# One stream of thirty expert blocks, with the second batch's results stored compactly and scattered by units

## Chip, cores and metric

The kernel runs on one core of a Trainium2 chip. The metric is the device time of one execution in microseconds; the median of three runs of the kernel before is 662.0 us (661.87 to 662.85).

## What is computed

Two transformer-like layers work on an input of two batches with 2048 tokens of 128 features. The first layer is a chunked state-space scan and a mixture of eight small experts; it isn't touched. The second layer is an attention without softmax, a layer norm, a router that picks two of eight experts for each token, the experts, and a last layer norm. What the change touches, cut from the reference:

```
logits = x @ router_w.T                      # (tokens, 8); the top 2 experts get weights g
h = relu(x @ w1[e].T + b1[e])                # 128 -> 512
y = h @ w2[e].T + b2[e]                      # 512 -> 128
out = layernorm(x + g_first * y_first + g_second * y_second)
```

## The kernel before

**The expert stage.** Each token of a batch is written twice, once for each of its experts, into a sorted list in DRAM (`x_sorted`). The list is cut into blocks of 512 rows, and each expert's part is padded to whole blocks: 4096 rows of 2048 tokens make at most NBK = 15 blocks. Two batches are 30 blocks, n = 0 to 29. A block loads its 512 rows (`load_x`, L483) and its expert's weights in two halves (`load_up`, L494, and `load_down`, L504); the PE transposes the rows (`turn_x`), forms four hidden slices of 128 features (`up`, q = 4n + f) and multiplies them back (`down`); ACT rounds, applies the biases and takes the result out (`out_y`, L1260); the PE turns it (`turn_y`) and DVE weights it (`take_y`, L1593) into one of six buffers `ysb`. Each product is made of three matmuls of high and low parts, which DVE splits (L1640). The `up` of a slice runs LAG = 2 slices ahead of its `down`.

**Order.** Every engine runs its own list in order and waits on semaphores. `experts(b)` is a loop over the 15 blocks of one batch, on PE, ACT and DVE; it is called twice, and each call begins with two blocks' transposes and two slices of `up`, and ends with the last `turn_y` and `take_y`. SP issues all plain DMAs in one list (L531 to L552), POOL all indirect ones.

**Second batch's preparation.** Attention, router and sorting of batch 1 run inside the first 15 blocks. In the slices q = 2 to 9 the PE makes eight pairs of 128 tokens (`half`), ACT copies them into a ring of four (`keep`), DVE takes the statistics (`stats3`), POOL makes the factors (`norm3`, L1814), and DVE the logits and the normed rows (`logits3`, `norm3` at L1604). From slice QS = 13 on DVE does the 45 steps of `sorter_dve` in portions; with step 38 the positions are there, and POOL scatters the rows of batch 1 into the sorted list with 32 indirect DMAs (`scatter`, L1825). `ranks` is the sorter's part on the PE.

**Results.** A result of batch 0 is stored with its padding (`store_y`), and fetched by token with 32 gathers on POOL (`get_y`, L1845). A result of batch 1 is scattered straight from `ysb` to token order, padding rows to a dump behind it, with four indirect DMAs for each of 15 blocks (`put_y`, L1836); a buffer `ysb` comes free when the scatter of its block has landed (`kept`, L403, waited for in `take_y`). In POOL's list the 60 scatters of `put_y` and 24 of the 32 gathers alternate, four and three for each block from block 18 on; the other eight gathers stand at the end.

**Closing.** Each batch has four tiles of 512 tokens. `finish` (L1615, DVE) adds the two results to the token and takes statistics, `ln_pool` (L579) makes the factors, `ln_act` (L594) applies them, `store` writes the tile. Tiles 0, 1 and 2 are closed inside the stream (`SUM_AT`: DVE at blocks 22, 25, 27; ACT two blocks later), the tiles 4 to 7 and 3 after it. `back` (L516) loads the results of a tile of batch 1, and waits for all scatters.

Of the kernel before, what the change touches and what calls it, by code (L numbers as in the profile page):

```python
# [166 lines left out]
def build_kernel(nc, x, xT, W_inT, conv_w, conv_b, A_log, dt_bias, D_skip, W_outT, w_gate, WdT, bd,  # L167
                 Wu, bu, Wq, router_wT, w1T, w2T, bias, const, sel, pad, out, wd, cs_d, xs_d, ys_d):
    ctx = ExitStack()
    with ctx:  # L170
# [250 lines left out]
        def _(sp_):  # L421
# [109 lines left out]
            for b in range(NB):  # L531
                last = NBK * (b + 1)
                for n in range(NBK * b, last):
                    if n % NBK == 0:
                        load_x(n)
                        load_x(n + 1)
                    e = load_up(n)
                    if n + 2 < last:
                        load_x(n + 2)
                    if 3 <= n < NBK + 3:  # L540
                        store_y(n - 3)
                    load_down(n, e)
                    if n - 4 in SUM_AT and n < last - 1:
                        store(SUM_AT[n - 4])
            store(1)
            store(2)
# [229 lines left out]
        def _(pe):  # L776
# [283 lines left out]
            def experts(b):  # L1060
                first, last = NBK * FT * b, NBK * FT * (b + 1)
                turn_x(NBK * b)
                turn_x(NBK * b + 1)
                up(first)
                up(first + 1)
                for q in range(first, last):
# [908 lines left out]
```

## Time and profile before

| | us |
|---|---|
| median of the runs | 662.0 |
| profiled execution, its time | 662.99 |
| profiled execution, its span | 661.3 |
| PE, DVE, ACT, POOL busy in the span | 503.0, 420.8, 371.3, 323.9 |

The span runs from the first instruction to the last; the execution's time is 1.7 us longer. Busy shares are averages over the whole span, of which the expert stage is the part from about 361 us on. In that stage `out_y` runs once for each block, so its 30 instructions (L1266) are the clock of the stream; below, E n is the start of `out_y` of block n.

### The profile page before, as it was taken

Reading aid. Unit: us, or ns where it says so; the run is one execution under the profiler, and the core shown is the slowest. Engines: PE = TensorE matmul, PEld = TensorE weight load, DVE = VectorE, ACT = ScalarE, POOL = GpSimd, SP = SyncE. Lnnn points to the kernel's source line nnn. Section 1 sums busy time; section 2 is a strip of 40 time slices with the busy share of each in tenths; the row PEclk is TensorE's granted clock in tenths of the full one; section 3 lists DMA queues with packets and bytes.
Section 4 is the critical chain, followed back from the end, with each engine's and each line's share of the span. In section 5 each row is a group of like instructions: output and inputs, shape, how many; then the busy total and the mean of one; then the engine's idle time right before and its main releaser. Section 6 shows DMA issues by size and latency. Waiting matters only on the chain.

```text
span 661.3 us, 8906 instructions
## 1 busy us (share of the span) xinstructions
PE 503.0 (76%) x2551; PEld 398.4 (60%) x2551; DVE 420.8 (64%) x1202; ACT 371.3 (56%) x736; POOL 323.9 (49%) x410
## 2 busy tenths in 40 slices
PE   3665889898989898784765896899968996886500
PEld 1644667686868687563644674688747885664300
DVE  3929789887887886677221388766654664564333
ACT  3255565848484845550311475598965984765404
POOL 0233743536353535553873061377000677777774
PEclk9677799989898987796756798999998997897855
DMA  7033506151415050400112555499736785664252
GB/s 241 24 121 99 202 15 210 28 192 46 155 33 185 18 201 9 145 1 16 46 47 87 177 160 161 145 290 304 237 128 223 245 252 164 183 203 138 72 171 80
DMA packets 31904, 90.16 MB, mean 136 GB/s; under 512 B 6752, under 2 KB 7232, under 8 KB 30480
## 3 DMA queue, kind: packets, MB, share of 16 engines
q1 hardware_dynamic: 26864, 79.23, 36.9%
q0 software_dynamic: 4992, 10.36, 4.7%
q8 instruction: 21, 0.34, 0.2%
q14 instruction: 27, 0.22, 0.1%
HBM read 65.82 MB, written 30.82 MB: 146 GB/s over the span
## 4 chain that ended last, share of the span: by engine, by line
PE 41%; POOL 21%; DVE 14%; issue 14%; ACT 7%; DMA 2%; SPq 0%; DVEq 0%; POOLq 0%; ACTq 0%
POOL y_back L1842 9%; PE ps L933 5%; PE ps L415 4%; PE ps L417 3%; PE ps L416 3%; DVE acc L1381 3%; PE ps L839 3%; ACT x L598 2%; POOL xs L1855 2%; PE ps L871 2%; PE ps L1058 2%; POOL rstdln L590 2%; PE ps L860 2%; PE ps L1055 2%; PE ps L857 2%
## 5 line engine op out<-in xcount | busy, mean ns | idle before, releaser
L1833 POOL DMA_INDIRECT x_sorted<-x,pos x64 | 62.9, 983 | 51.8 <-DVE le L70 24.6
L1842 POOL DMA_INDIRECT y_back<-z,did x44 | 43.9, 999 | 64.5 <-DVE z L1601 51.8
L1640 DVE TENSOR_TENSOR x_lo<-acc,x_hi 128x512 fp32r<-128x512 f32 x60 | 41.2, 686 | 41.9 <-ACT x_hi L1287 41.9
L598 ACT ACTIVATE x<-x,shiftln,rstdln 128x128 f32<-128x128 f32 x80 | 32.8, 483 | 56.6 <-POOL shiftln L592 56.6
L1381 DVE SCALAR_TENSOR_TENSOR acc<-raw,convw_sb,acc 128x512 f32<-128x512 f32 x72 | 57.5, 801 | 6.5 <-ACT raw L1151 5.2
L415 PE MATMUL ps<-wst,stage 128*128 128x512 f32 x120 | 52.2, 435 | 0.0
L417 PE MATMUL ps<-wst,stage 128*128 128x512 f32 x120 | 49.5, 412 | 0.0
L416 PE MATMUL ps<-wst,stage 128*128 128x512 f32 x120 | 49.3, 411 | 0.0
L933 PE MATMUL ps<-Wu_sb,h 128*128 128x128 f32 x256 | 42.8, 318 | 4.9 <-DVE h L1495 4.9
L933 PEld LDWEIGHTS ps<-Wu_sb,h 128*128 128x128 f32 x256 | 37.4, 222 | 9.6 <-DVE h L1495 6.4
L1287 ACT ACTIVATE x_hi<-ps,bsel 128x512 fp32r<-128x512 f32 x60 | 42.4, 707 | 0.0
L1283 ACT ACTIVATE acc<-ps,bsel 128x512 f32<-128x512 f32 x60 | 42.0, 699 | 0.4 <-PE ps L417 0.4
L1283 ACT ACTIVATE raw<-ps,bsel 128x512 f32<-128x512 f32 x60 | 42.1, 702 | 0.0
L1266 ACT ACTIVATE rows<-ps,bsel 128x512 f32<-128x512 f32 x30 | 20.7, 690 | 34.8 <-PE ps L1058 34.8
L1215 ACT ACTIVATE h<-ps,bd_sb 128x512 f32<-128x512 f32 x32 | 21.9, 686 | 31.9 <-PE ps L417 31.8
L1793 POOL TENSOR_TENSOR z<-xs,z 128x512 f32<-128x512 f32 x16 | 23.4, 1465 | 30.0 <-DVE xs L1457 29.7
L415 PE MATMUL ps<-x_hi,Win_hi 128*128 128x512 f32 x40 | 23.5, 588 | 15.2 <-POOL x_lo L1751 10.7
L1055 PE MATMUL ps<-x_hi,stage 128*128 128x512 f32 x60 | 28.4, 474 | 8.2 <-issue 8.2
L1149 ACT ACTIVATE acc<-ps,convb_sb,convw_sb 128x512 f32<-128x512 f32 x24 | 18.5, 769 | 23.1 <-PE ps L417 23.0
L1258 ACT ACTIVATE wst<-ps 128x512 fp32r<-128x512 f32 x30 | 18.4, 612 | 23.0 <-PE ps L1013 23.0
L1803 POOL TENSOR_TENSOR x1T_lo<-x1T,x1T_hi 128x512 fp32r<-128x512 f32 x8 | 10.8, 1350 | 39.3 <-ACT x1T_hi L1209 39.3
L1590 DVE TENSOR_TENSOR wst<-ps,wst 128x512 fp32r<-128x512 f32 x30 | 20.6, 685 | 14.7 <-ACT wst L1258 14.6
(279 smaller groups left out, 1535.4 us busy)
## 6 DMA issues: line engine op xcount, KB each, us to landing
stage<-w_split SPq DMA_DIRECT2D x60, 512.0 KB, 4.9
w_split<-wst SPq DMA_DIRECT2D x8, 1024.0 KB, 10.2
xg<-x_sorted SPq DMA_DIRECT2D x30, 264.0 KB, 3.3
x_sorted<-in_pad SPq DMA_DIRECT2D x6, 1056.0 KB, 8.7
rows<-decay_rows SPq DMA_DIRECT2D x8, 512.0 KB, 4.9
y_back<-z SPq DMA_DIRECT2D x9, 256.0 KB, 3.2
wraw<-in_w1T SPq DMA_DIRECT2D x8, 256.0 KB, 9.0
wraw<-in_w2T SPq DMA_DIRECT2D x8, 256.0 KB, 9.5
```

Source lines behind the costliest of these rows:

```text
L415: pe.matmul(dst, a_hi, b_hi, start=start, stop=False)
L416: pe.matmul(dst, a_hi, b_lo, start=False, stop=False)
L417: return pe.matmul(dst, a_lo, b_hi, start=False, stop=stop)
L598: ins = nc.scalar.activation(x[:, c, :], x[:, c, :], ACT.Identity, scale=stats[k][t % len(stats[k])][2][:, c:c + 1], bias=shift[k][t % len ...
L933: pe.matmul(ps4[5][:, c, :], h0[:, m, q], Wu_sb[:, m, :], start=m == 0, stop=False)
L1055: pe.matmul(dst, st[:, 2, r], h1_hi[i], start=f == 0, stop=False)
L1283: S.activation(h1[q % RH], bank[:, :], ACT.Relu, bias=bsel[b][:, j, f:f + 1]).then_inc(s_relu, 1)
L1287: S.activation(h1_hi[q % RH], bank[:, :], ACT.Relu, bias=bsel[b][:, j, f:f + 1]).then_inc(s_hhi, 1)
L1381: s_tap.inc(V.scalar_tensor_tensor(out=a, in0=raw[:, i, k:k + TILE], scalar=convw_sb[:, i, k:k + 1], in1=a, op0=ALU.mult, op1=ALU.add))
L1640: V.tensor_tensor(h1_lo[i], h1[i], h1_hi[i].bitcast(F32), ALU.subtract).then_inc(s_hlo, 1)
L1833: L.indirect_dma_start(xs_d[b][:, :], bass.IndirectOffsetOnAxis(ap=pos[b][:, k, c:c + 1], axis=0), x3[b][:, c, :], None).then_inc(s_scat, 16)
L1842: L.indirect_dma_start(ys_d[b][:, :], bass.IndirectOffsetOnAxis(ap=did[n % RD][:, c:c + 1], axis=0), ysb[n % RY][:, c, :], None).then_inc( ...
```

## The change

The two calls of `experts(b)` become one loop over 30 blocks on PE, ACT and DVE, and SP's list likewise. The preparation of batch 1 is spread: the halves come at q = 2, 4, 5, 7, 8, 10, 11, 13, and the sorter starts at QS = 18, in other portions. Logits and normed rows of batch 1 move from DVE to POOL. A new `places` on DVE computes for each block of batch 1 its row in a list without padding; `store_c` stores block after block there (each overwrites the padding of the one before) with the token numbers beside it, `load_c` loads it back in eight units of 512 rows into buffers of their own, and `put_c` scatters a unit with four indirect DMAs. POOL's list is now in one piece: eight `norm3`, 32 scatters, 24 gathers, the factors of tile 0, 8 gathers, the factors of tiles 1 to 3, 32 scatters, the factors of tiles 4 to 7. Tiles 0 to 3 are closed in the stream, at blocks 18, 20, 22, 24.

```diff
-QS = QA + 13
+PREP = tuple(QA + 2 + (3 * i + 1) // 2 for i in range(NCHUNK // 4))
+QS = PREP[-1] + 5
...
-        ORDER = (0, 1, 2, 4, 5, 6, 7, 3)
+        ORDER = tuple(range(NT))
-        SUM_AT = {NBK + 7: 0, NBK + 10: 1, NBK + 12: 2}
+        SUM_AT = {NBK + 3: 0, NBK + 5: 1, NBK + 7: 2, NBK + 9: 3}
+        UNITS = 2 * T // BLK
+        SLIP = NBK - UNITS
...
-            return s_ysc[n % RY], 16 * CH * len(range(n, NBK - 1, -RY))
+            return s_cst, 32 * (n - NBK + 1)
...
+            def store_c(n):
+                j = n - NBK
+                if j == 0:
+                    sp_.wait_ge(s_off.sem, s_off.per)
+                o = sp_.value_load(place[0:1, j:j + 1], min_val=0, max_val=2 * T)
+                sp_.wait_ge(s_ysb, n + 1)
+                sp_.wait_ge(s_did, j + 1)
+                if j >= 1:
+                    sp_.wait_ge(s_cst, 32 * j)
+                sp_.dma_start(yc_d[bass.ds(o, BLK), :].rearrange("(p c) q -> p c q", c=CH), ysb[n % RY]).then_inc(s_cst, 16)
+                sp_.dma_start(dc_d[bass.ds(o, BLK), :].rearrange("(p c) q -> p (c q)", c=CH), did[n % RD][:]).then_inc(s_cst, 16)
+            def load_c(m):
+                sp_.wait_ge(s_cst, 32 * (m + SLIP + 1))
+                if m == 0:
+                    sp_.wait_ge(s_pev, TC)
+                if m >= 4:
+                    sp_.wait_ge(s_ysc[m % 4], 16 * CH * (m // 4))
+                sp_.dma_start(yc[m % 4], yc_d[BLK * m:BLK * (m + 1), :].rearrange("(p c) q -> p c q", c=CH)).then_inc(s_yc[m % 4], 16)
+                sp_.dma_start(dc[m % 4][:], dc_d[BLK * m:BLK * (m + 1), :].rearrange("(p c) q -> p (c q)", c=CH)).then_inc(s_yc[m % 4], 16)
...
+            for n in range(last):
+                e = load_up(n)
+                if n + 2 < last and (n + 2) // NBK == n // NBK:
+                    load_x(n + 2)
+                if 3 <= n < NBK + 2:
+                    store_y(n - 3)
+                load_down(n, e)
+                if n + 2 < last and (n + 2) // NBK != n // NBK:
+                    load_x(n + 2)
+                if n == NBK + 1:
+                    store_y(NBK - 1)
+                if n >= NBK + 3:
+                    store_c(n - 3)
+                if n >= NBK + SLIP + 4:
+                    load_c(n - NBK - SLIP - 4)
+                if n - 4 in SUM_AT:
+                    store(SUM_AT[n - 4])
+            for n in range(last - 3, last):
+                store_c(n)
+                if n == last - 3:
+                    load_c(n - 1 - NBK - SLIP)
+                if n < last:
+                    load_c(n - NBK - SLIP)
...
-                    if q == QS + 3:
+                    if q == QS + 5:
                         ranks(1, ps[7])
...
-                    advance(sort, {0: 7, 1: 6, 2: 4, 3: 6, 5: 7, 6: 7, 7: 5, 8: 5}.get(q - QS, 0))
+                    advance(sort, {0: 7, 1: 6, 3: 4, 4: 6, 6: 4, 7: 4, 8: 4, 9: 4, 10: 4, 11: 4}.get(q - QS, 0))
+                    if q == FT * NBK // 2:
+                        dve.wait_ge(s_rb.sem, 2 * s_rb.per)
+                        places()
...
+                if b == 1:
+                    pool.wait_ge(s_ln3r, 4 * (g + 1))
+                    L.tensor_tensor(lg[:, 2 * i:2 * i + 2, :], xp[:, g % 4, :, P:P + NE],
+                                    rstd3[:, at].unsqueeze(2).to_broadcast([P, 2, NE]), ALU.mult).then_inc(s_lg, 1)
+                    for k in range(2):
+                        c = slice(2 * g + k, 2 * g + k + 1)
+                        ins = L.tensor_scalar(x3[b][:, 2 * i + k, 0:P], xp[:, g % 4, k, 0:P], rstd3[:, c], shift3[:, c],
+                                              ALU.mult, ALU.add)
+                    ins.then_inc(s_ln3n, 1)
...
+            def put_c(m):
+                pool.wait_ge(s_yc[m % 4], 32 * (m // 4 + 1))
+                for c in range(CH):
+                    L.indirect_dma_start(ys_d[1][:, :], bass.IndirectOffsetOnAxis(ap=dc[m % 4][:, c:c + 1], axis=0),
+                                         yc[m % 4][:, c, :], None).then_inc(s_ysc[m % 4], 16)
...
             def experts():
...
+                for g in range(TC // 2):
+                    norm3(TC // 2 + g)
+                scatter(1, 0, 2 * TC)
+                get_y(0, 3 * 2 * CH)
+                ln_pool(pool, "ln4", 0)
+                get_y(3 * 2 * CH, 4 * 2 * CH)
+                for u in range(1, NT // NB):
+                    ln_pool(pool, "ln4", u)
+                for m in range(UNITS):
+                    put_c(m)
+                for u in range(NT // NB, NT):
                     ln_pool(pool, "ln4", TURN[u])
```

## Rows read from the trace of the kernel before

**Rows 1.** Page, the chain that ended last: its shares by line

```profile
POOL y_back L1842 9%; PE ps L933 5%; PE ps L415 4%; PE ps L417 3%; PE ps L416 3%; DVE acc L1381 3%; PE ps L839 3%; ACT x L598 2%; POOL xs L1855 2%; PE ps L871 2%; PE ps L1058 2%; POOL rstdln L590 2%; PE ps L860 2%; PE ps L1055 2%; PE ps L857 2%
```

**Rows 2.** Timeline, ACT, out_y of blocks 0, 7, 15, 21, 22, 28, 29: start, duration

```profile
379.88 0.70 ACT L1266 ACTIVATE rows<-ps,bsel 128x512 f32<-128x512 f32 x1
...
442.74 0.69 ACT L1266 ACTIVATE rows<-ps,bsel 128x512 f32<-128x512 f32 x1 [0.66 <-PE ps L1058]
...
505.47 0.69 ACT L1266 ACTIVATE rows<-ps,bsel 128x512 f32<-128x512 f32 x1 [0.62 <-PE ps L1058]
...
544.22 0.69 ACT L1266 ACTIVATE rows<-ps,bsel 128x512 f32<-128x512 f32 x1 [0.66 <-PE ps L1058]
558.52 0.69 ACT L1266 ACTIVATE rows<-ps,bsel 128x512 f32<-128x512 f32 x1 [8.51 <-PE ps L1058]
...
614.12 0.69 ACT L1266 ACTIVATE rows<-ps,bsel 128x512 f32<-128x512 f32 x1 [1.08 <-PE ps L1058]
...
621.11 0.69 ACT L1266 ACTIVATE rows<-ps,bsel 128x512 f32<-128x512 f32 x1 [1.32 <-PE ps L1058]
```

**Rows 3.** Windows: length; PE, PEld, DVE, ACT, POOL busy; granted clock; DMA, GB/s

```profile
379.90:398.50 18.60, 16.93 (x88) 12.57 (x88) 16.30 (x66) 13.86 (x28) 13.20 (x30) 1.00 0.50 157
398.50:429.80 31.30, 24.88 (x103) 17.84 (x102) 25.04 (x79) 18.14 (x32) 5.44 (x7) 0.89 0.49 153
442.70:481.50 38.80, 38.80 (x191) 31.25 (x189) 24.64 (x51) 34.33 (x60) 16.70 (x17) 1.00 0.84 276
498.20:505.00 6.80, 6.80 (x24) 5.54 (x25) 2.02 (x8) 2.91 (x5) 0.00 (x0) 0.73 0.54 200
```

**Rows 4.** Timeline, POOL: norm3, first and last scatter of batch 1, last put_y

```profile
379.58 0.23 POOL L1818 TENSOR_SCALAR rstd<-mv 128x2 f32<-128x2 f32 x1 [23.59 <-DVE mv L1541]
...
381.66 0.24 POOL L1818 TENSOR_SCALAR rstd<-mv 128x2 f32<-128x2 f32 x1
...
387.37 0.78 POOL L1819 TENSOR_SCALAR shift<-mv 128x2 f32<-128x2 f32 x1
...
423.45 1.09 POOL L1833 DMA_INDIRECT x_sorted<-x,pos  x1 [24.56 <-DVE le L70]
...
463.46 0.95 POOL L1833 DMA_INDIRECT x_sorted<-x,pos  x1 [0.30 <-issue]
...
630.23 0.95 POOL L1842 DMA_INDIRECT y_back<-z,did  x1 [0.30 <-issue]
```

**Rows 5.** Timeline, DVE: a split, and the first adds of tiles 0, 4, 5 and 3

```profile
387.38 0.68 DVE L1640 TENSOR_TENSOR Wd_lo<-raw,Wd_hi 128x512 fp32r<-128x512 f32 x1
...
552.20 0.69 DVE L1623 TENSOR_TENSOR xdt<-xs,x 128x512 f32<-128x512 f32 x1 [5.41 <-DMA xs<-y_back,pos]
...
636.72 0.69 DVE L1623 TENSOR_TENSOR x<-h,x 128x512 f32<-128x512 f32 x1 [13.48 <-DMA h<-y_back]
...
639.31 0.67 DVE L1623 TENSOR_TENSOR xdt<-xs,x 128x512 f32<-128x512 f32 x1
...
648.45 0.66 DVE L1623 TENSOR_TENSOR x<-xT_sb,x 128x512 f32<-128x512 f32 x1
```

**Rows 6.** Lines: busy us, mean ns of one, then idle before

```profile
L1610 DVE TENSOR_SCALAR x<-xp,rstd,shift 128x128 f32<-128x128 f32 x16 | 4.8, 342 | 0.0
...
L1776 POOL TENSOR_TENSOR wst<-wraw,wst 128x512 fp32r<-128x512 f32 x16 | 20.0, 1266 | 0.0
```

**Rows 7.** DMA issues: KB each, median us from issue to landing

```profile
stage<-w_split SPq DMA_DIRECT2D x60, 512.0 KB, 4.9
...
y_back<-z SPq DMA_DIRECT2D x9, 256.0 KB, 3.2
```

**Rows 8.** Timeline, SP's queue: load_up 13, store_y 10, first load of back

```profile
464.39 0.35 SPq L500 DMA_DIRECT2D stage<-w_split  x1
...
468.17 0.33 SPq L514 DMA_DIRECT2D y_back<-z  x1
...
632.52 0.39 SPq L523 DMA_DIRECT2D h<-y_back  x1
```

More of the change, by code:

```diff
@@ L529, in store @@
                 sp_.dma_start(out[:, CH * u:CH * (u + 1), :], o_sb[r % 4]).then_inc(s_out[r % 4], 16)
[L531 to L546, printed above, removed]
+            load_x(0)
+            load_x(1)
+            last = NB * NBK
+            for n in range(last):
[21 more added lines that the diff above has]
+                    load_c(n - NBK - SLIP)
             for u in range(NT // NB, NT):
                 back(u)
-            for u in ORDER[3:]:
+            for u in range(NT // NB, NT):
                 store(u)
@@ L1058, in down, with experts @@
                 pe.matmul(dst, st[:, 2, r], h1_lo[i], start=False, stop=f == FT - 1).then_inc(s_down, 1)
[L1060 to L1066, printed above, removed]
+            def experts():
+                last = NB * NBK * FT
+                turn_x(0)
+                turn_x(1)
+                up(0)
+                up(1)
+                for q in range(last):
                     n, f = divmod(q, FT)
@@ L1120, in _ @@
             rounds(round_, time_steps)
-            for b in range(NB):
-                experts(b)
+            experts()
         @block.scalar
@@ L1267, in out_y, with experts @@
                              ).then_inc(s_yT, 1)
-            def experts(b):
-                first, last = NBK * FT * b, NBK * FT * (b + 1)
-                split_x(NBK * b)
-                split_x(NBK * b + 1)
-                for q in range(first, last):
+            def experts():
+                split_x(0)
+                split_x(1)
+                for q in range(NB * NBK * FT):
                     n, f = divmod(q, FT)
-                    j = n - NBK * b
+                    b, j = divmod(n, NBK)
                     bank = ps[up_bank[q % RU]]
-                    if q == first:
+                    if f == 0 and j == 0:
                         act.wait_ge(s_rb.sem, s_rb.per * (b + 1))
@@ L1338, in _ @@
             rounds(round_, time_steps)
-            for b in range(NB):
-                experts(b)
-            for u in ORDER[3:]:
+            experts()
+            for u in range(NT // NB, NT):
                 ln_act(act, "ln4", TURN[u], o_sb[TURN[u] % 4])
@@ L1737, in _ @@
             rounds(round_, time_steps)
-            for b in range(NB):
-                experts(b)
-            for u in ORDER[3:]:
+            experts()
+            for u in range(NT // NB, NT):
                 weave(finish(u))
@@ L1814, in norm3 @@
             def norm3(g):
+                b, i = divmod(g, TC // 2)
                 at = slice(2 * g, 2 * g + 2)
```

106 lines of the change are left out of this document (44 added, 62 removed).

## The prediction

> **What bounds the kernel now.** I read the page's chain first: the most time of any line lies with the scatters of `put_y` [rows 1]. Then the stream's clock, `out_y` [rows 2]. The rows there cut the expert stage into four stretches. E 0 to E 7 takes 62.9 us, 9.0 for a block. E 7 to E 15 takes 62.7 for eight blocks. E 15 to E 29 takes 115.6 for fourteen, 8.3 each. From E 29 to the end of the span, 661.3, are 40.2.
>
> Against these stands the pace of the undisturbed stream, the third window of [rows 3]: six blocks in 38.8 us, 6.46 each, with the PE busy all the time, ACT for 34.3 and DVE for 24.6 (4.1 for a block). PE is the bound there and nothing the change does makes a block's matmuls cheaper, so the stage can lose its holes and no more. At 6.46 the three stretches would last 45.2, 51.7 and 90.4 us; the holes are 17.7, 11.0 and 25.2. The first is DVE: it is busy 16.3 of 18.6 and 25.0 of 31.3 us with the preparation of batch 1 [rows 3]. The second is the break between the two `experts` calls, which also costs clock: after it PE runs at a granted 0.73 for 6.8 us, half of it near the 1.2 GHz level (the last window of [rows 3]). The third is POOL: four scatters and three gathers for a block, at a pitch of 1.29 us (32 scatters from 423.45 to 463.46 [rows 4]), are 9.0 us where a block has 6.46, so `take_y` waits for buffers, `finish` for gathers (5.41 us at tile 0 [rows 5]), ACT for factors.
>
> **The change part by part.**
>
> *Preparation, E 0 to E 7.* In blocks 1 and 2 PE's busy time exceeds two undisturbed blocks by 16.93 − 12.92 = 4.0 us [rows 3], eight halves or so at 0.5. In the new spread 2.7 halves fall on a block. DVE loses its norms (4.8 us [rows 6]) and logits there and keeps 2 us of statistics on top of 4.1, less than 6.46, so the PE sets the pace: 6.46 + 2.7 × 0.5 = 7.7, three blocks 23.1. The sorter then lies in blocks 4 to 7. Its work is what DVE does in blocks 3 to 5 beyond the usual: 25.0 − 3 × 4.1 = 12.7 us; `places` adds five small steps, some 1.4 (0.28 a step, from the same 12.7 over 45). A block has 4.1 + 14.1/4 = 7.6 us of DVE work. If DVE were full, a block takes 7.6; at the fill of 80% that blocks 3 to 5 had, 9.5. I take 8.7, nearer the second, as portions come in bursts, but PE's wait for the sorter (`ranks`) and ACT's (`sorter_act`) now get a slice more of lead. Together 23.1 + 34.8 = 57.9, bounds 53.5 and 62.9 (as before). Gain 5.0; E 7 falls on 437.8, E 6 on 429.1.
>
> *Norms on POOL.* One `norm3` takes 2.1 us before (379.58 to 381.66 [rows 4]). Added are a small product and two 128x128 operations. The trace has none of that shape on POOL: at least the small ops' 0.23 us each, at most the 1.27 of a 128x512 op [rows 4, 6]. I take a quarter of the latter and a start, 0.4, as columns are the nearest measure: 3.2 us a group. Halves arrive every 1.5 slices, 2.9 us, so the last group ends 2 to 3 us behind its statistics, and there are four slices until the sorter needs it: nothing on the path. But POOL and DVE disturb each other: the 0.23 us operation at 387.37 takes 0.78, and DVE's split of two inputs runs from 387.38 [rows 4, 5]. The Trainium skill (SBUF — State Buffer, section "SBUF: two separate sides") says that a DVE operation with two SBUF inputs and a GpSimd operation that reads SBUF lock each other out for the whole instruction. The rows agree with that. By that rule every added POOL operation could wait out a split; what it would do here is the last rival below.
>
> *The break between batches, E 7 to E 15.* One stream removes the drain and refill (11.0). What is late next is the sorted list. The position steps end in slice 27 instead of 20, at about E 6 + 1; the scatters start 0.8 later, at 430.9, against 423.45; the last of 32 starts 40.0 later and lands after 2.3 (630.23 to the load at 632.52 that waited for the same kind [rows 4, 8]): 473.2. `load_x(15)` waits for it on SP, in iteration 13, and behind it stands `load_up(14)`. Issued at 473.6, it lands 4.9 later [rows 7], at 478.5. PE wants it two slices and a transpose, 3.2 us, after E 12 = 437.8 + 5 × 6.46 = 470.1, so at 473.3. That is a hole of about 5.5. The hole of the break cost clock afterwards, 0.27 of 6.8 us, or 1.8; I book 2.0 again. E 15 = 489.5 + 7.5 = 497.0, gain 8.5 against 505.5. Bounds of the hole: 0 (scatter in time) and 11 (as before).
>
> *The second half, E 15 to E 29.* Of 60 scatters 32 remain, and they read buffers of their own, so `take_y` no longer waits for POOL. New stops, in order: (a) `store_y(14)` is moved an iteration forward on SP, ahead of `load_up(17)`. By block 10 as a pattern, its data is ready at 468.17, where `load_up` of that place went at 464.39 [rows 8]: 4.2 late with its issue. It lands at 473.5 and PE wants it 3.2 after E 11 (442.74 + 4 × 6.46 = 468.6), at 471.8. Hole 1.7. (b) Gathers start when `store_y(14)` has landed (3.2 [rows 7]), at E 15 + 2.9, back to back; tile 0's eight are there at + 16, when DVE comes to them at E 17 + 1.6 = + 16.2 with (a): no wait. (c) The factors of tile 0 stand behind 24 gathers: E 15 + 2.9 + 31.0 + 1.8 = + 35.7. ACT wants them two slices ahead of E 20, at + 31.8: wait 3.9. (d) Four `finish` at 0.8: between E 21 and E 22 lie 14.3 us, of which 6.46 is the pace, 5.41 the gather and 2.0 the clock, leaving 0.4; DVE's sum (4.1 + 2.6 [rows 3, 5]) exceeds it by 0.3. Portions fall unevenly on slices, so I take twice that. Together 3.2. (e) Four `ln_act` at 0.5, as E 28 to E 29 took 6.99 with one: 2.0. `store_c` and `load_c` hide in SP's gaps: the former waits for data that is ready by then and for a store that went 6.46 us ago and takes 3.2; without that cover SP's next weight load is late. Sum 90.4 + 1.7 + 3.9 + 3.2 + 2.0 = 101.2, gain 14.4. E 29 = 598.2, against 621.1.
>
> *The end.* Before, `back` starts 11.4 us after E 29 [rows 2, 8]. Now the last four units are bound by POOL: block 27's store goes at E 28 − 0.5, unit 4's load follows a us later, lands at E 28 + 3.8; 16 scatters, the last starting 15 × 1.29 = 19.4 later and landing after 2.3, end at E 28 + 25.5 = E 29 + 19.0. Loads of units 5 to 7 come earlier than POOL needs them. If each load had to end a store first, with POOL waiting, it would be up to 6.4 more. From `back` on 28.8 us passed with five tiles; four remain, and the last starts after three steps of 2.59, not at 648.45 [rows 5]: 644.5, 4.0 less, 24.8. Tail 19.0 + 24.8 = 43.8: loss 3.6.
>
> **Sum.** 5.0 + 3.5 + 14.4 − 3.6 = 19.3 us (the second is 8.5 less 5.0, which E 15 already holds). Of the profiled 662.99 that leaves 643.7; the median of the runs is 1.0 lower, so I forecast 662.0 − 19.3 = 642.7.
>
> **Rivals.**
> - *The sorted list is in time.* If the sorter's blocks run quicker than the list is needed later, or the PE is later by itself at block 13, the hole of 5.5 and its clock go: 635.2. For: DVE has 6 us less to do. Against: 32 scatters last 40 us whatever DVE does. Chance 0.2.
> - *The stop at tile 0 grows.* The gathers begin as the stream does its heaviest DMA (0.84 of the engines [rows 3]), land late, and `finish` stops DVE as before: 5.4 + 2.0 more, 650.1. Against: eight of them now go in one run instead of over three blocks. Chance 0.13.
> - *Not one stream.* If SP's list holds back so that the 15th block starts as late as before (E 15 = 505.5), 8.5 of the gain is missing: 651.2. Chance 0.05.
> - *Slower: POOL becomes the bound of the preparation.* The ring of four between ACT and POOL makes every half wait for the norm of four groups before. At the upper price, 1.27 and a gap of 0.08 for each added operation, a group takes 2.1 + 4.05 = 6.1 us, eight end at 379.6 + 49 = 428.6, where the sorter wants them at about 405.5 (E 3 = 403.0 and half a block). It starts 23 us late, and the scatter, the list and the stream follow: 666. It turns slower from 5.7 us a group on. For: the 0.78 us row. Against: most small operations there take 0.23. Chance 0.05.
>
> The forecast itself has 0.57.
>
> **The numbers.** A difference of 0.2% (1.3 us) is about what a measurement of this kernel tells from none. Every case but the last is faster by over 8 us: faster 0.93, same 0.02, slower 0.05. The range takes the list in time with half the sorter's bound and no wait for factors (635.2 − 4) to the late gathers with POOL's longer end (650.1 + 4): 630 to 655, leaving out the slower case and mishaps beyond it.
>
> **What would show it.** Right: E 0 to E 7 near 58, PE idle near 473 to 479 with SP waiting for scatters before `load_x(15)`, no DVE wait for buffers after E 15, ACT waiting for POOL's factors once before E 20, E 29 near 598 and `back` near 617. Wrong: blocks 1 to 3 at over 9 us with ACT waiting for POOL, a stream at POOL's pace after E 15, or a tail over 48 us.

## The result, and the profile after

The median falls from 662.1 us to 653.4 (four runs each, ratio 0.988, interval 0.984 to 0.992). The profiled execution took 653.19 us with a span of 651.4. The gain, 8.8 us, is under half of the forecast 19.3; between the two profiled executions it is 9.8. By the stretches between the starts of `out_y` (L1303 now):

| us | before | forecast | after |
|---|---|---|---|
| E 0 to E 7 | 62.9 | 57.9 | 59.6 |
| E 7 to E 15 | 62.7 | 59.2 | 60.7 |
| E 15 to E 29 | 115.6 | 101.2 | 106.1 |
| E 29 to the end | 40.2 | 43.8 | 46.1 |

E 0 itself came 1.1 us earlier than before; nothing ahead of it was changed, and over the runs below it lies between 377.0 and 383.9. Stretches are compared here rather than totals for that reason; each is that of one profiled execution.

The clock of the stream, blocks 0, 7, 15, 16, 19, 20, 22 and 29 (timeline of ACT: start, duration, in brackets the idle time before and its releaser), against [rows 2]:

```profile
378.83 0.69 ACT L1303 ACTIVATE rows<-ps,bsel 128x512 f32<-128x512 f32 x1 [0.16 <-PE ps L1096]
...
438.40 0.69 ACT L1303 ACTIVATE rows<-ps,bsel 128x512 f32<-128x512 f32 x1 [2.44 <-PE ps L1096]
...
499.14 0.69 ACT L1303 ACTIVATE rows<-ps,bsel 128x512 f32<-128x512 f32 x1 [0.66 <-PE ps L1096]
...
509.48 0.69 ACT L1303 ACTIVATE rows<-ps,bsel 128x512 f32<-128x512 f32 x1 [2.45 <-PE ps L1096]
...
530.16 0.69 ACT L1303 ACTIVATE rows<-ps,bsel 128x512 f32<-128x512 f32 x1 [0.69 <-PE ps L1096]
540.51 0.69 ACT L1303 ACTIVATE rows<-ps,bsel 128x512 f32<-128x512 f32 x1 [0.17 <-PE ps L1096]
...
557.26 0.69 ACT L1303 ACTIVATE rows<-ps,bsel 128x512 f32<-128x512 f32 x1 [2.45 <-PE ps L1096]
...
605.28 0.69 ACT L1303 ACTIVATE rows<-ps,bsel 128x512 f32<-128x512 f32 x1 [1.31 <-PE ps L1096]
```

Where an undisturbed block takes 6.46, blocks 16, 20 and 22 took 10.2 to 10.4 each. The windows show what kind of stops these are (length; busy time of PE, PEld, DVE, ACT, POOL; granted clock; DMA share), against [rows 3]: blocks 8 to 12, the break, block 16, block 22.

```profile
438.40:470.70 32.30, 32.30 (x161) 26.41 (x160) 21.54 (x47) 28.98 (x50) 24.77 (x25) 1.00 0.82 265
470.70:486.20 15.50, 9.16 (x34) 6.66 (x33) 4.74 (x12) 6.02 (x10) 1.92 (x2) 0.78 0.54 185
499.10:509.50 10.40, 8.35 (x33) 6.46 (x33) 4.81 (x12) 5.93 (x11) 6.08 (x6) 0.84 0.76 260
547.00:557.30 10.30, 8.36 (x34) 6.45 (x33) 7.14 (x22) 7.46 (x15) 2.23 (x4) 0.83 0.83 242
```

In each of the last three windows PE has a hole and a lowered clock besides. The holes, from the timeline of PE: the sorted rows and the weights at the break, then one late weight load in block 16, one in block 20, and the hole of block 22.

```profile
477.25 0.35 PE L1051 MATMUL ps<-const_sb,xg 128*128 128x128 f32 x1 [4.44 <-DMA xg<-x_sorted]
...
481.42 0.76 PE L421 MATMUL ps<-wst,stage 128*128 128x512 f32 x1 [1.90 <-DMA stage<-w_split]
...
504.40 0.48 PE L421 MATMUL ps<-wst,stage 128*128 128x512 f32 x1 [2.05 <-DMA stage<-w_split]
...
534.93 0.47 PE L421 MATMUL ps<-wst,stage 128*128 128x512 f32 x1 [1.56 <-DMA stage<-w_split]
...
552.18 0.48 PE L421 MATMUL ps<-wst,stage 128*128 128x512 f32 x1 [1.94 <-DVE wst L1638]
```

For block 22 the profile names DVE's split of rows, but that is the semaphore that moved last and not the one that PE lacked. This matmul is the first `up` of block 23, and its rows were split a block earlier (DVE L1638, 544.15 to 544.83); the split that ends at 552.12 belongs to block 24. In e1, an experiment below, PE starts the same matmul 1.4 us ahead of the same split (first fence, from e1). What came 0.25 us before PE went on is the weights, issued at 544.23 and landed 7.7 us later (second fence, from after: the queue's timeline, then the view of this load alone); 0.25 to 0.4 us lie between landing and matmul in the other waits for weights too. So blocks 16, 18, 20, 22, 24 and 26 all have a hole for weights, 2.05, 1.03, 1.56, 1.94, 0.98 and 0.98.

```profile
554.97 0.44 PE L421 MATMUL ps<-wst,stage 128*128 128x512 f32 x1
...
556.35 0.69 DVE L1638 TENSOR_TENSOR wst<-ps,wst 128x512 fp32r<-128x512 f32 x1
```

```profile
544.23 0.36 SPq L506 DMA_DIRECT2D stage<-w_split  x1
...
DMA to landing us min/median/max: 7.7/7.7/7.7
```

In block 20 ACT also waits, for the factors of tile 0, which POOL makes behind 24 gathers (first line: the first gather; second: ACT):

```profile
501.65 0.99 POOL L1898 DMA_INDIRECT xs<-y_back,pos  x1 [28.63 <-DMA y_back<-z]
```

```profile
536.40 0.88 ACT L636 ACTIVATE xdt<-xdt,shiftln,rstdln 128x128 f32<-128x128 f32 x2 [2.76 <-POOL shiftln L630]
```

The rest of POOL's list [rows 4]: a group of the new norms (its two 128x128 operations are the `x2` line), the first and the last scatter of batch 1, the first scatter of unit 4 and the last of all.

```profile
386.49 0.57 POOL L1855 TENSOR_SCALAR rstd<-mv 128x2 f32<-128x2 f32 x1 [0.71 <-DVE mv L1576]
...
388.40 0.69 POOL L1863 TENSOR_TENSOR rblg<-xp,rstd 128x16 f32<-128x16 f32 x1
389.09 0.88 POOL L1867 TENSOR_SCALAR x<-xp,rstd,shift 128x128 f32<-128x128 f32 x2
390.05 0.24 POOL L1855 TENSOR_SCALAR rstd<-mv 128x2 f32<-128x2 f32 x1
...
430.90 1.42 POOL L1879 DMA_INDIRECT x_sorted<-x,pos  x1 [24.15 <-DVE ej L70]
...
472.06 0.96 POOL L1879 DMA_INDIRECT x_sorted<-x,pos  x1 [0.30 <-issue]
...
607.52 0.96 POOL L1886 DMA_INDIRECT y_back<-xT_sb,dc  x1 [0.63 <-DMA dc<-y_where]
...
626.46 0.96 POOL L1886 DMA_INDIRECT y_back<-xT_sb,dc  x1 [0.31 <-issue]
```

DMA issues (KB each, median us from issue to landing), against [rows 7]; the two of 2 KB carry the token numbers:

```profile
stage<-w_split SPq DMA_DIRECT2D x60, 512.0 KB, 4.9
...
y_compact<-z SPq DMA_DIRECT2D x11, 256.0 KB, 4.2
...
xT_sb<-y_compact SPq DMA_DIRECT2D x8, 256.0 KB, 3.7
...
y_where<-did SPq DMA_DIRECT2D x15, 2.0 KB, 5.4
...
dc<-y_where SPq DMA_DIRECT2D x8, 2.0 KB, 4.4
```

### The profile page after: what moved, and what is told of

It is laid out like the page before. It is cut to its first block, busy times and chain, and to the rows that moved or that the text cites. A ratio compares the mean times of both kernels' runs of the same rounds, so it can differ in the third digit from the quotient of the medians.

```text
span 651.4 us, 9029 instructions
## 1 busy us (share of the span) xinstructions
PE 498.9 (77%) x2551; PEld 395.5 (61%) x2551; DVE 416.5 (64%) x1183; ACT 371.1 (57%) x736; POOL 309.4 (48%) x406
## 3 DMA queue, kind: packets, MB, share of 16 engines
q1 hardware_dynamic: 33488, 85.31, 41.8%
## 4 chain that ended last, share of the span: by engine, by line
PE 38%; POOL 19%; DVE 16%; issue 11%; ACT 9%; DMA 6%; SPq 1%; DVEq 0%; ACTq 0%; POOLq 0%
POOL x_sorted L1879 7%; PE ps L971 5%; PE ps L421 4%; DVE acc L1416 3%; PE ps L422 3%; PE ps L423 3%; POOL xs L1898 3%; ACT x L636 2%; PE ps L877 2%; POOL y_back L1886 2%; PE ps L909 2%; PE ps L898 2%; DMA stage<-w_split 2%; PE ps L1096 2%; PE ps L895 2%
## 5 line engine op out<-in xcount | busy, mean ns | idle before, releaser
L421 PE MATMUL ps<-wst,stage 128*128 128x512 f32 x120 | 51.9, 433 | 11.0 <-DMA stage<-w_split 8.5
L422 PE MATMUL ps<-wst,stage 128*128 128x512 f32 x120 | 48.5, 404 | 0.0
L423 PE MATMUL ps<-wst,stage 128*128 128x512 f32 x120 | 48.4, 403 | 0.0
L971 PE MATMUL ps<-Wu_sb,h 128*128 128x128 f32 x256 | 44.3, 327 | 4.9 <-DVE h L1530 4.9
L971 PEld LDWEIGHTS ps<-Wu_sb,h 128*128 128x128 f32 x256 | 38.8, 230 | 9.8 <-DVE h L1530 6.4
L1886 POOL DMA_INDIRECT y_back<-xT_sb,dc x32 | 32.3, 1008 | 20.7 <-DMA dc<-y_where 12.1
L625 POOL TENSOR_SCALAR rstdln<-mvln 128x4 f32<-128x4 f32 x24 | 9.7, 404 | 61.4 <-DVE mvln L609 60.2
L1303 ACT ACTIVATE rows<-ps,bsel 128x512 f32<-128x512 f32 x30 | 20.7, 690 | 30.6 <-PE ps L1096 30.6
L421 PEld LDWEIGHTS ps<-wst,stage 128*128 128x128 f32 x120 | 23.3, 194 | 17.1 <-issue 9.3
L1898 POOL DMA_INDIRECT xs<-y_back,pos x16 | 16.3, 1018 | 33.2 <-DMA y_back<-z 28.6
```

The source lines that it names most:

```text
L421: pe.matmul(dst, a_hi, b_hi, start=start, stop=False)
L422: pe.matmul(dst, a_hi, b_lo, start=False, stop=False)
L423: return pe.matmul(dst, a_lo, b_hi, start=False, stop=stop)
L971: pe.matmul(ps4[5][:, c, :], h0[:, m, q], Wu_sb[:, m, :], start=m == 0, stop=False)
L1886: L.indirect_dma_start(ys_d[1][:, :], bass.IndirectOffsetOnAxis(ap=dc[m % 4][:, c:c + 1], axis=0), yc[m % 4][:, c, :], None).then_inc(s_ys ...
L1898: L.indirect_dma_start(yl[u][:, k, c, :], None, ys_d[0], bass.IndirectOffsetOnAxis(ap=pos[0][:, k, at:at + 1], axis=0)).then_inc(s_yget[u] ...
```

## Experiments

Every kernel is the one after the change with the edit shown, beside the kernel before on the same chip. Its stretches and the ratio of its time to before, with interval:

| run | E 0–7 | 7–15 | 15–29 | 29–end | median us | ratio |
|---|---|---|---|---|---|---|
| after | 59.6 | 60.7 | 106.1 | 46.1 | 653.4 | 0.988 (0.984–0.992) |
| e1_store_c_first | 59.6 | 60.1 | 105.9 | 44.7 | 656.0 | 0.990 (0.984–0.996) |
| e2_store14_later | 59.6 | 60.0 | 107.8 | 44.1 | 653.8 | 0.985 (0.979–0.992) |
| e3_ln0_earlier | 59.6 | 59.1 | 105.4 | 44.1 | 651.3 | 0.983 (0.976–0.990) |
| e4_finish_spread | 59.6 | 59.5 | 108.3 | 44.4 | 653.2 | 0.980 (0.972–0.988) |
| e6_old_scatter | 58.5 | 62.1 | 116.9 | 40.2 | 660.1 | 0.999 (0.995–1.003) |
| e11_half_weights | 59.6 | 59.2 | 103.7 | 45.5 | 652.3 | 0.988 (0.982–0.994) |
| e12_closings_later | 59.6 | 61.3 | 96.8 | 45.3 | 647.3 | 0.981 (0.973–0.988) |
| e18_closings_only | 59.6 | 60.8 | 103.1 | 44.7 | 649.9 | 0.979 (0.975–0.984) |
| e5_sort_earlier | 58.3 | 56.8 | 107.2 | 44.4 | 648.4 | 0.978 (0.973–0.984) |
| e7_norms_dve | 60.5 | 60.3 | 106.0 | 45.0 | 655.3 | 0.988 (0.981–0.994) |
| e8_where_early | 59.6 | 61.6 | 108.7 | 42.1 | 654.1 | 0.984 (0.977–0.992) |
| e14_combo | 59.7 | 56.5 | 98.1 | 44.5 | 640.9 | 0.971 (0.965–0.976) |
| e16_combo_sort | 58.3 | 53.5 | 99.3 | 43.1 | 639.2 | 0.962 (0.958–0.967) |
| e17_combo_ln20 | 58.4 | 53.4 | 96.5 | 43.4 | 634.4 | 0.957 (0.954–0.961) |

### One stop at a time

e1: SP stores a block's result ahead of the next weights, not behind them.

```diff
                 if 3 <= n < NBK + 2:
                     store_y(n - 3)
+                if n >= NBK + 3:
+                    store_c(n - 3)
                 load_down(n, e)
...
-                if n >= NBK + 3:
-                    store_c(n - 3)
```

> The stores of the compact list go ahead of load_down on SP instead of behind it. Theory (SP's list): the register load and the two stores behind load_down push the next load_up late, and PE's waits for weights after E 15, 6.6 us in six places, are that. They fall to about 2 (the one of store_y(14) at block 16 stays), E 15 to E 29 falls from 106.1 to about 102, the time from 653.2 to about 649. Rival (the DMA engines are full and weights land late whenever they are issued): load_up is issued sooner, but the waits stay within 1 us of 6.6 and the time within 1.5 us of 653. Second rival: the wait now falls on load_down, and PE waits in the middle of the blocks for as much.

PE's waits for weights after E 15 sum to 5.8 us against 8.5 (6.6 by the releasers that the profile names, as the expectation counts, and the 1.94 of block 22): those of blocks 18, 20, 22 and 24 are gone, but block 16 has 2.48 and block 28, which had none, 2.27, and the stretch is as long as in after. SP's order moves the waits and doesn't remove them; the theory fell.

e2: `store_y(14)` back in its old place.

```diff
-                if 3 <= n < NBK + 2:
+                if 3 <= n < NBK + 3:
                     store_y(n - 3)
...
-                if n == NBK + 1:
-                    store_y(NBK - 1)
```

> store_y(14) goes back to its place by the pattern, one iteration later. Theory: PE's hole of 2.05 us at block 16 and the 1.8 us of lower clock behind it go (block 16 takes 6.5 in place of 10.3), the time is 649 to 650; the gathers start where they did, because the result is ready only then. Rival: the gathers start later by a block (6.5 us) and the factors of tile 0, for which ACT waits 2.8 us ahead of block 20, take back what block 16 gave: 653 to 656.

Block 16 takes 6.46, as foreseen, and block 18 13.0: DVE now waits for tile 0's gathers, and PE behind it. The gathers started 3.2 us after E 15 against 2.5, so the early store had bought them 0.7.

```profile
522.29 0.80 PE L1094 MATMUL ps<-Win_lo,stage 128*128 128x512 f32 x1 [3.40 <-DVE Win_lo L1675]
```

e3: the factors of tile 0 earlier on POOL.

```diff
-                get_y(0, 3 * 2 * CH)
+                get_y(0, 2 * 2 * CH)
                 ln_pool(pool, "ln4", 0)
-                get_y(3 * 2 * CH, 4 * 2 * CH)
+                get_y(2 * 2 * CH, 4 * 2 * CH)
```

> The factors of tile 0 stand behind 16 gathers in POOL's list instead of 24. Theory: ACT's wait of 2.76 us for them goes and block 20 takes some 8 us in place of 10.35 (the wait for weights of 1.56 there stays), 651. POOL waits 1 to 2 us for the statistics of tile 0, and the gathers of tiles 2 and 3 move back by some 4 us, which finish(2) at 549.5 can bear. Rival (finish(2) then waits for its gathers or something else holds block 20): the time stays at 653 and another wait of 2 us or more shows.

Block 20 takes 7.7, as expected; block 22 still 9.8, where PE waits 1.1 us for weights and ACT now 2.2 for the factors of tile 1, which POOL made later. Of the 2.7 us gained at block 20, 0.7 are left at E 29.

e4: the adds of `finish` a slice earlier.

```diff
-                        advance(done, (0, 2, 4, 4)[f])
+                        advance(done, (2, 4, 0, 4)[f])
```

> Where finish is woven into a block its two adds come in slices 0 and 1 instead of 1 and 2, so that they don't stand ahead of the split of the next block's rows. Theory: PE's hole of 1.94 us at block 22 and the 1.8 us of lower clock behind it go (block 22 takes 6.5 to 7 in place of 10.2), the time is 649 to 651. Rival (DVE's load is what counts, not the place): the hole moves to another slice, the sum over the four blocks with finish is the same, 653.

Block 22 takes 8.1, but block 26 has a hole of 2.04 for weights and takes 10.3, and E 15 to E 29 is 2.2 longer. The theory was wrong about block 22: the adds weren't what held it, since e1, with the adds where after has them, takes 7.8 there. Its four times spread from 648 to 658, so its ratio doesn't tell.

**What the four have in common.** E 15 to E 20 takes 41.4 us in after, and 41.8, 42.1 and 42.0 in e1, e2 and e4, however the stops ahead of block 20 fall; five undisturbed blocks are 32.3. Only e3 has 39.3. The factors of tile 0 are made 37.2 us after E 15 in after, 37.7, 38.0 and 37.4 in e1, e2 and e4, and in each of these ACT waits for them at block 20: 2.76, 1.75, 1.63 and 2.20. So the 20th block is pinned by POOL's list: whatever PE gains ahead of it, it waits there.

### Two places at once

e12 is e2, with the four closings a block later.

```diff
-        SUM_AT = {NBK + 3: 0, NBK + 5: 1, NBK + 7: 2, NBK + 9: 3}
+        SUM_AT = {NBK + 4: 0, NBK + 6: 1, NBK + 8: 2, NBK + 10: 3}
```

> store_y(14) in its old place as in the earlier run, and the four tiles closed at blocks 19, 21, 23, 25 in place of 18, 20, 22, 24. Theory (the earlier run only moved the hole from block 16, 3.9, to the wait for tile 0's gathers in block 18, 3.4 and clock): with the closings a block later neither shows, ACT no longer waits for the factors of tile 0, and E 15 to E 29 falls to 98 to 101, the time to 646 to 649. Rival (the stops come from DMA and SP load and show elsewhere): E 15 to E 29 stays at 105 or more, 653.

E 15 to E 29 falls by 9.3 us to 96.8; no block of it takes over 7.8, no wait of PE's there is over 0.9, the clock is 1.00 with the DMA engines at 0.90 (window of E 15 to E 29, columns as above):

```profile
502.00:598.80 96.80, 92.57 (x434) 70.12 (x432) 68.61 (x182) 85.33 (x153) 56.53 (x64) 1.00 0.90 261
```

e18 has the closings alone:

> Only the closings are a block later; store_y(14) stays ahead of load_up(17). Theory (two causes that add): block 16 keeps its hole and its clock, 10 to 11 us; the stops at tile 0's factors and at the adds go, E 15 to E 29 is 96.8 + 4 = 100 to 102, the time 649 to 650. Rival (the early store_y alone was what set the rest off): E 15 to E 29 stays near 105, 653.

Block 16 keeps 10.9 and the stretch is 103.1: 6.3 over e12, of which 4.5 lie at block 16. Two causes, then: the closings woven in a block too early, and the early store, worth the 4.5 of block 16 once nothing behind it is pinned. That is read from the stretches, 106.1 (after), 107.8 (e2), 103.1 (e18) and 96.8 (both). The medians are too coarse for it: e12 and e18 have 0.981 and 0.979, and the kernel before itself ran between 657 and 668 us over these experiments.

### Is it the DMA engines?

e11 loads half the bytes of the weights from block 15 on.

```diff
+                k = 2 if n < NBK else 1
-                sp_.dma_start(stage[n % 2][:, 0:2, :].rearrange("p k q -> p (k q)").bitcast(F32),
-                              wd[bass.ds(e, 1), :, 0:2 * TILE].rearrange("o p q -> (o p) q")).then_inc(s_wup[n % 2], 16)
+                sp_.dma_start(stage[n % 2][:, 0:k, :].rearrange("p k q -> p (k q)").bitcast(F32),
+                              wd[bass.ds(e, 1), :, 0:k * TILE].rearrange("o p q -> (o p) q")).then_inc(s_wup[n % 2], 16)
```

(and `load_down` likewise)

> From block 15 on only the high parts of the weights are loaded, 256 KB in place of 512 for each half; the low parts that the matmuls read there are those of earlier blocks, so that part of the computation is left out; every instruction, wait and issue on SP stays. It takes some 0.4 us of transfer time of every 1 out of the DMA engines, which were busy 0.80 to 0.90 of E 15 to E 29 where PE's own pace leaves 90.4 us. Theory (DMA load: the weights landed in 5.6 to 6.4 us there in place of 4.9, with two buffers a block has 6.46 for issue and landing): landings near 3.5, no wait for weights, E 15 to E 29 near 98 to 100, 645 to 647. Rival (SP issues them late, the landing doesn't matter): waits for weights shrink only by what the transfers get shorter, some 2 us in all, and the stops for ACT and DVE stay: 650 to 652.

PE's waits for weights go but for one of 1.34 at block 16, so they were a matter of landing times. But the stretch is only 2.4 us shorter. Ahead of the pin block 16 gained 2.3, and block 20 took 13.1, since ACT waits the longer for the factors, made again 37.2 us after E 15: E 15 to E 20 is 41.8, and the DMA load isn't the limit there. Behind the pin it counts: E 20 to E 29 takes 61.9, where after has 64.8 and the seven other kernels whose closings stand where after has them (e1 to e5, e7 and e8) 64.0 to 67.0; block 22 falls from 10.2 to 7.8. With whole weights the late one falls now on block 22 (after, e2, e5) and now on 26 or 28 (e1, e4, e7, e8).

```profile
533.01 0.49 ACT L638 ACTIVATE xdt<-xdt,shiftln,rstdln 128x128 f32<-128x128 f32 x1 [5.05 <-POOL shiftln L632]
```

### What the parts were worth

e6 keeps the stream and the new preparation, with the results as before the change (`put_y` for `put_c`, five tiles after the stream).

```diff
-                for m in range(UNITS):
-                    put_c(m)
...
+                for n in range(NBK + 1, NB * NBK):
+                    put_y(n - 1)
+                    if 3 <= n - NBK < 11:
+                        get_y(3 * (n - NBK - 3), 3 * (n - NBK - 2))
+                    if n in SUM_AT:
+                        ln_pool(pool, "ln4", TURN[SUM_AT[n]])
```

> One stream of 30 blocks and the new preparation stay, but the second batch's results go out as before the change: four scatters a block straight from ysb, padding included, three gathers between them, the closings at blocks 22, 25 and 27, the tail with five tiles. Theory (compaction gave only what after's trace shows, 9.5 us of E 15 to E 29 less 5.9 of tail): E 15 at 499 as after, E 15 to E 29 again near 115.6, the tail near 40, the time 655 to 658. Rival (compaction is worth the 10.8 us forecast and something else of the change costs 10): 662 to 664. Second rival (it is worth nothing): 653.

It takes what the kernel before takes. E 15 is reached 5.0 us sooner after E 0 than before, but then POOL's list holds DVE at its old closings, and PE behind it (5.68, 4.53 and 3.74 us), and E 15 to E 29 is 116.9. Against it after has 10.8 us less there and 5.9 more in the tail. So the one stream has no measured worth by itself; the compaction, with the earlier closings that it allows, has 7 us (0.988 against 0.999).

```profile
549.96 0.79 PE L1065 MATMUL ps<-Win_lo,stage 128*128 128x512 f32 x1 [5.68 <-DVE Win_lo L1646]
...
581.42 0.79 PE L1065 MATMUL ps<-Win_lo,stage 128*128 128x512 f32 x1 [4.53 <-DVE Win_lo L1646]
```

e7 has the logits and normed rows of batch 1 on DVE again.

```diff
+                    if q - 3 in PREP:
+                        weave(logits3(TC // 2 + PREP.index(q - 3)))
+                        weave(norm3(TC // 2 + PREP.index(q - 3)))
```

> Logits and normed rows of batch 1 go back from POOL to DVE, in the same slices; all else stays. Theory (POOL did them for 0.44 us an operation, beside the path, and DVE gains what it no longer does, some 7 us in four blocks with about 9 us to spare): E 0 to E 7 grows by 1 to 3 us from 59.6, the first scatter by as much, the time 654 to 656. Rival (DVE had room enough, the move was worth nothing): 653 within 0.7, E 0 to E 7 within 0.5 of 59.6. Second rival (DVE and POOL hold each other up, and with the work on DVE both are quicker): 651.

E 0 to E 7 grows by 0.9, all in block 3; in the median it can't be told from after. The move to POOL gave about a microsecond.

e5 starts the sorter two slices earlier.

```diff
-QS = PREP[-1] + 5
+QS = PREP[-1] + 3
```

> The sorter of batch 1 starts two slices earlier (five become three after the last half). Theory (the list is late because of where the sorter's portions were put; DVE was busy 0.76 of blocks 4 and 5): the first scatter starts 3 to 4 us earlier against E 0 (52.1 in after), PE's wait for the sorted rows at block 13 falls from 4.4 to about 0.7, the wait for weights behind it (1.9) stays, E 7 to E 15 falls from 60.7 to 56 to 57.5, the time to 649 or 650. Rival (DVE's load decides): E 0 to E 7 grows by as much as the scatter gains, and block 13 keeps some 15 us: 653.

The first scatter starts 46.7 us after E 0 against 52.1, PE's wait for the sorted rows is gone, that for weights remains, and E 0 to E 7 is 1.3 shorter too. The list was late by where the portions stood, not by DVE's load.

```profile
426.43 1.42 POOL L1879 DMA_INDIRECT x_sorted<-x,pos  x1 [18.66 <-DVE ej L70]
```

```profile
476.78 0.76 PE L421 MATMUL ps<-wst,stage 128*128 128x512 f32 x1 [2.74 <-DMA stage<-w_split]
```

e8 stores the token numbers in a chain of their own, and loads them ahead of a unit's results.

```diff
+            def store_w(n):
...
+                offs[n] = sp_.value_load(place[0:1, j:j + 1], min_val=0, max_val=2 * T)
+                sp_.wait_ge(s_did, j + 1)
+                if j >= 1:
+                    sp_.wait_ge(s_dst, 16 * j)
+                sp_.dma_start(dc_d[bass.ds(offs[n], BLK), :].rearrange("(p c) q -> p (c q)", c=CH), did[n % RD][:]).then_inc(s_dst, 16)
```

> The token numbers of a block are stored in a chain of their own, a block's time after its rows are there, and loaded ahead of the results, so that a result's store no longer waits for the small store of the one before (5.4 us). Theory (put_c(4) came 3.9 us later than forecast because of these small transfers): it starts at E 29 + 0 or earlier in place of E 29 + 2.2, the tail falls from 46.1 to 43 to 44, and some of the waits for weights after E 15 go with the shorter list on SP: 649 to 651. Rival (the results' own store and load, 4.2 and 3.7, set it): put_c(4) at E 29 + 2 again, 653.

Unit 4 starts at E 29 − 1.8, without a wait, and the tail is 42.1. The theory holds for the tail; in the stream a hole at block 28 and a longer one at block 16 took it back.

```profile
607.57 0.96 POOL L1897 DMA_INDIRECT y_back<-xT_sb,dc  x1 [0.30 <-issue]
```

### Together

e14 is e1, e2, e4, e8 and the later closings, and at the break `load_up(14)` goes ahead of `load_x(15)`:

```diff
                 e = load_up(n)
-                if n + 2 < last and (n + 2) // NBK == n // NBK:
+                if n == NBK - 1:
+                    load_x(NBK)
+                if n + 2 < last and n != NBK - 2:
                     load_x(n + 2)
```

> All of it together: store_c ahead of load_down, store_y(14) in its old place, closings a block later, the adds of finish in slices 0 and 1, the token numbers stored and loaded ahead of the results in a chain of their own, and at the break load_up(14) ahead of load_x(15). Theory (each stop of after has its own cause, and together they can be taken away): E 7 to E 15 falls by 1.9 for the weights and some clock to 58, E 15 to E 29 to 96 to 99, the first load of a unit comes 2 to 4 us earlier in the tail: 640 to 644. Rival (a common limit, DMA load, keeps the sum of the holes): E 15 to E 29 stays over 103, 648 to 651.

At the break the wait for weights is gone and block 13 takes 11.3. ACT waits for the factors of tile 0 at block 21 now: with no other stop PE arrives there too soon, and E 15 to E 21 is 42.1, the old pin a block later. e16 adds e5 and e3:

> The combination of the run before (640.9) with the sorter two slices earlier and the factors of tile 0 behind 16 gathers. Theory: block 13 falls from 11.3 to 7 or 8 (the wait of 3.2 for the sorted rows and its clock go), block 21 from 9.8 to 7.5 (ACT's wait for the factors), E 15 to E 29 near 96, the time 634 to 637. Rival (the earlier sorter pushes the preparation, and the gathers of tiles 2 and 3, later by 3 us, hold DVE at block 23): 639 to 641.

Block 13 falls to 8.3, block 21 to 7.5. But POOL stops 1.8 us for the statistics of tile 0, the factors of tile 1, behind the last gather, come 53.1 us after E 15 (50.8 in e14), and block 23 takes 11.0: the next pin. e17 puts the factors of tile 0 behind 20 gathers:

```diff
-                get_y(0, 3 * 2 * CH)
+                get_y(0, 5 * CH)
                 ln_pool(pool, "ln4", 0)
-                get_y(3 * 2 * CH, 4 * 2 * CH)
+                get_y(5 * CH, 4 * 2 * CH)
```

> The combination with the earlier sorter and the factors of tile 0 behind 20 gathers. Theory: POOL waits 1 to 2 us for the statistics of tile 0 in place of 4, ACT waits under 1 us for any factors, no block from 14 to 29 takes over 8.5 us, E 15 to E 29 is 96 to 97, the time 634 to 637. Rival (a stop shows elsewhere): one block over 9 us, 638 to 640 as before.

POOL doesn't stop for tile 0, tile 1's factors come 51.7 us after E 15, and no block from 13 on takes over 8.5 us; the clock stays at 1.00. The time is 634.4, faster than both kernels (window of E 15 to E 29):

```profile
490.10:586.60 96.50, 92.25 (x434) 70.31 (x433) 69.26 (x182) 85.33 (x152) 59.38 (x65) 1.00 0.88 265
```

## Why the prediction was right in kind and wrong in size

The direction, the range and the places of the stops that it named held, the range near its slow end; the gain was 9.8 us of the profiled time (9.9 of the span), not 19.3. The stretches' shortfalls are 1.7, 1.5, 4.9 and 2.3, less 1.1 for E 0. The step that failed most is the second half.

- **Preparation.** Blocks 1 to 3 took 9.4, 8.3 and 8.3 where 7.7 was forecast, blocks 4 to 7 33.6 where 34.8 was. In blocks 1 and 2 PE was busy 17.41 of 17.7 us, so PE does set the pace; what was too small is the price of a half. Its 0.5 came from 4.0 us of PE over "eight halves or so", but only six of the eight lie between E 0 and E 2 before (24 matmuls of L988, four to a half): that is 0.67 each, and 6.46 + 2.7 × 0.67 is 8.3, as blocks 2 and 3 measured. (With 0.5 the sum is 7.8, not 7.7; that slip of 0.3 in three blocks is made good by another at the break, where 478.5 − 473.3 is 5.2 and not 5.5.) The norms cost POOL 0.44 an operation (0.4 forecast), a group took 3.6, and nothing waited for it.
- **POOL and DVE in each other's way.** The 128x16 product took 0.69 in the group shown, and 0.336 in the mean of eight. The two of 0.69 and 0.70 began in a DVE split with both inputs in SBUF (fence below); four that ran beside a DVE operation with an input in PSUM (`ps`) took 0.22. This agrees with the Trainium skill (SBUF — State Buffer, section "SBUF: two separate sides"), by which a DVE operation with two SBUF inputs and a GpSimd operation that reads SBUF shut each other out. The eight groups ended at 406.75 all the same; the rival built on it (428.6) didn't come.

```profile
388.33 0.69 DVE L1677 TENSOR_TENSOR x_lo<-acc,x_hi 128x512 fp32r<-128x512 f32 x1 [0.75 <-ACT x_hi L1323]
```

- **The break.** The first scatter started at 430.90, to a tenth as forecast, the last at 472.06 (470.9). The tenth is luck: E 0 came 1.1 early, and after E 0 the scatter started at 52.1 for 51.0. The holes were 4.44 and 1.90, together 6.3 for 5.5; the clock cost 2.7 where 2.0 was booked (15.5 − 6.46 − 6.3). The mechanism held. What the step took as given need not be so: e5 shows that the list could come 5.4 us sooner, e14 that the second hole is SP's order.
- **The second half.** This step failed. It was a sum of stops, (a) 1.7 + (c) 3.9 + (d) 3.2 + (e) 2.0, with the new transfers at nothing ("hide in SP's gaps"). Its 4.9 us fall into two parts, before and behind E 20.
  - *The pin, 2.5 us.* E 20 was to come at + 38.9 after E 15 and came at + 41.4. The factors of tile 0 were ready at + 37.2 where + 35.7 was forecast, 24 gathers taking 32.6 for 31.0, and E 20 came 4.1 behind them for 3.2: term (c) was mis-sized. The stops ahead of the pin don't add to it. (a) took 3.9 and not 1.7, since its hole cost 1.8 in clock that was booked only at the break and in (d); but PE only came the later to the pin, where ACT's wait was 2.76 and not 3.9, and to remove (a) gains nothing until the pin itself is moved (e12).
  - *The late weights, 2.4 us.* "Hide in SP's gaps" held for SP's issue times and not for the transfers: stores, loads and gathers raised the DMA share of the stretch from 0.60 to 0.85 (windows of E 15 to E 29), weights landed in 5.8 us in the median between 500 and 605, up to 7.7, where 4.9 was taken, and two buffers leave 6.46 for issue and landing. Behind the pin this cost time at block 22: 10.2, of which 1.94 is the hole and 1.8 the clock behind it, where 6.46 with (d) and (e) is 7.8. e11, with half the bytes, has 7.8 there.
  - *(d) and (e)* were nearly right: e12, in which neither (a) nor (c) shows, takes 96.8, where 90.4 + 3.2 + 2.0 is 95.6; the last block, 1.0 shorter than booked, flatters that.
- **The tail.** `back` came at E 29 + 23.6 against + 19.0. Unit 4 was to start at E 28 + 3.8 and started at + 7.7: the loads and stores of token numbers took 4.4 and 5.4 us in the median, where 3.2 was taken for any transfer, and a store waits for the one before it. The two that POOL's start hung on, from the chain that ended last:

```profile
595.15 5.67 DMA y_where<-did
...
602.46 4.80 DMA dc<-y_where
```

  e8 gives unit 4 at E 28 + 3.7. The last block of the stream took 5.5, not 6.5, having no `up` left to do, which makes E 29 a us early. From `back` on it took 22.5 instead of 24.8, and that is luck: 4.1 us lie between the landing of the last store and the end of the span before, 1.8 after, for which the forecast had no term. The span ends 0.2 us behind POOL's last instruction, a drain; its length in ns, before and after:

```profile
L170 POOLq DRAIN  x1: 7848/7848/7848, 653.2 to 653.2; - x1
...
L171 POOLq DRAIN  x1: 5563/5563/5563, 645.6 to 645.6; - x1
```

Rivals: the sorted list wasn't in time, but e5 makes it so, and E 7 to E 15 is 3.9 us shorter there. "The stop at tile 0 grows" didn't happen in after, where PE came late itself; it did in e2, where DVE waits 4.2 us for the gathers and PE 3.4 behind it.

## What to carry to other kernels

Where several engines each have a fixed list, compare the clock of each list from a common start (here gathers and factors from E 15) before adding up stops: the latest one pins the consumer, and stops ahead of it are not additive, in either direction. A single undo that moves nothing therefore doesn't clear its suspect; change the suspected pin and the stop together. Price transfers, tiny ones too, by landings under the load that the change itself makes. And where an engine waits for several semaphores, check the releaser that the profile names against the code: at block 22 it was the wrong one.

## What was not expected of the hardware

- **Short holes cost clock.** Holes of 2.05 and 1.94 us in blocks 16 and 22 of after came with a granted 0.84 and 0.83, matmuls at a pitch of 0.43 us (the 1.2 GHz level) in place of 0.23 for some 3.5 us, and 1.8 us of loss behind the hole. Those of 1.56 and less left 1.00. But it isn't the hole's length alone: the same wait in block 16 was 2.27 us in e7, where block 16 kept 1.00 and the next matmul took 0.39 (first fence); in e8 it was 3.17, with 0.85, and the next took 0.63 (second). A hole of 2.84 in block 26 of e7 left 1.00 too, one of 2.00 in block 28 of e8 came with 0.83. What else decides isn't shown.

```profile
507.19 0.47 PE L421 MATMUL ps<-wst,stage 128*128 128x512 f32 x1 [2.27 <-DMA stage<-w_split]
507.50 0.39 PE L422 MATMUL ps<-wst,stage 128*128 128x512 f32 x1
```

```profile
507.04 0.59 PE L421 MATMUL ps<-wst,stage 128*128 128x512 f32 x1 [3.17 <-DMA stage<-w_split]
507.43 0.63 PE L422 MATMUL ps<-wst,stage 128*128 128x512 f32 x1
```

- **2 KB can take as long as 256 KB.** Token numbers, 16 bytes on each of 128 partitions, landed in 5.4 us stored and 4.4 loaded; the 256 KB beside them in 4.2 and 3.7. Each small transfer was issued 0.4 to 0.9 us behind a large one on the same queue, which may be why it is the slower. e8 loads the small one first, and there both take about as long:

```profile
xT_sb<-y_compact SPq DMA_DIRECT2D x8, 256.0 KB, 3.5
...
dc<-y_where SPq DMA_DIRECT2D x8, 2.0 KB, 3.4
```

  The Trainium skill (DMA: Bandwidth & Descriptors, section "Anatomy of one DMA — SWDGE (gpsimd) path") puts the fixed cost of a DMA on GpSimd's path at about 2.0 us, most of it the confirmation of the last write. The DMAs here are on SP's queue; the quickest of the small ones in e8 landed in 2.0 us, and the medians lie between 3.4 and 5.4.
- **POOL's last drain isn't free.** It took 7.85 us before and in e6, the two kernels with 156 indirect DMAs on POOL, and 5.56 or 5.57 in the fourteen with 128. The count and the kind of scatter changed together, so which of them sets it isn't shown.
